# The second contraction of a two-layer interaction network on TensorE: its groups taken two chunks at a time, three results to a PSUM bank

### What is the reference?

```python
x = x_emb                                   # (512, 39, 16) float32: batch, fields, width
for W in (W0, W1):                          # (128, 39*39) and (128, 128*39)
    last = x.shape[1]
    inter = (x[:, :, None, :] * x_emb[:, None, :, :]).reshape(B, last * F, D)
    x = jnp.einsum('bid,hi->bhd', inter, W)
    outs.append(x.sum(axis=-1))
return jnp.concatenate(outs, axis=-1)       # (512, 256)
```

### What does the change do?

`groups(c, pair)` becomes `groups_of_two(pair)`, called in every odd chunk for the two chunks before the last one, and once in the tail. Its eight groups go out in three stages: three groups into p_acc 0 and 1, three into 2 and 3, two into p_acc 0 and the bank of out_acc 0 (at the last pair x1_acc 1). The third stage waits for the first copy of the same pair. ScalarE copies six parts for each pair. x1t is doubled. At the start, chunk 0's loads, products and `pairs` come before chunk 1's; in the tail, two p parts and a W1 piece change places; squares are rounded in chunks 2, 4, 8 and 10.

```diff
+P_PARTS = 6
+SQUARED_AT = (2, 4, 8, 10)
-        x1t = sb("x1t", [P, CW])
+        x1t = sb("x1t", [P, 2, CW])
-        p_acc = [ps(f"p_acc{n}", [P, CW])[:, 0:2 * GW] for n in range(GROUPS)]
+        p_acc = [ps(f"p_acc{n}", [P, CW])[:, 0:3 * GW] for n in range(4)]
+        out_acc0 = ps("out_acc0", [P, CW])
+        def p_part(pair, n):
+            last, half = n // 2, n % 2
+            spare = (out_acc0 if pair + 1 < CHUNKS // 2 else x1_acc[1])[:, 0:2 * GW]
+            bank = p_acc[n] if n < 4 else (p_acc[0][:, 0:2 * GW], spare)[half]
+            return bank, range(3 * last, min(3 * last + 3, 2 * GROUPS)), half
...
             load_three(0)
             load_w0(0)
-            load_three(1)
             load_fourth(0)
             load_w0(1)
             load_w0(2)
+            load_three(1)
...
-            pool.wait_ge(w0_loaded[2], 16)
+            pool.wait_ge(first_loaded[1], 16)
...
             def turned_to_sbuf(c):
                 act.wait_ge(x1_turned, c + 1)
-                if c >= 1:
-                    act.wait_ge(p_done, GROUPS * c)
-                act.activation(x1t[:, :], turned[:, :], ACT.Copy).then_inc(turned_out, 1)
+                if c >= 2:
+                    act.wait_ge(p_done, P_PARTS * (c // 2))
+                act.activation(x1t[:, c % 2, :], turned[:, :], ACT.Copy).then_inc(turned_out, 1)
-            def p_to_sbuf(c, n):
...
+            def p_to_sbuf(pair):
+                for n in range(P_PARTS):
+                    bank, groups, half = p_part(pair, n)
+                    act.wait_ge(p_done, P_PARTS * pair + n + 1)
...
                 if c + 1 < CHUNKS:
                     high(c + 1, 0)
                     high(c + 1, 1)
-                turned_to_sbuf(c - 1)
-                if c == 2:
+                else:
+                    late_p_to_high(0)
+                    late_p_to_high(1)
+                if c == 3:
                     act.wait_ge(weights_low, 4)
                     act.wait_ge(step_done[1], WHOLE_PAIRS)
-                for g in range(GROUPS):
-                    p_to_sbuf(c - 2, g)
+                if c % 2 == 1:
+                    p_to_sbuf((c - 3) // 2)
+                turned_to_sbuf(c - 1)
                 if c + 2 == CHUNKS:
                     late_w1_to_high(0)
-                elif c + 1 == CHUNKS:
-                    late_w1_to_high(1)
-                if c % PER_PIECE == 2 and c // PER_PIECE + 1 < PIECES:
-                    square(c // PER_PIECE + 1)
-            late_p_to_high(0)
+                if c in SQUARED_AT:
+                    square(SQUARED_AT.index(c) + 1)
             x1_to_sbuf(CHUNKS - 1)
-            late_p_to_high(1)
-            for g in range(GROUPS):
-                p_to_sbuf(CHUNKS - 2, g)
+            late_w1_to_high(1)
             turned_to_sbuf(CHUNKS - 1)
             late_p_to_high(2)
             late_p_to_high(3)
             late_w1_to_high(2)
             late_p_to_high(4)
             late_p_to_high(5)
-            for g in range(GROUPS):
-                p_to_sbuf(CHUNKS - 1, g)
+            p_to_sbuf(CHUNKS // 2 - 1)
...
-            def groups(c, pair):
...
+            def groups_of_two(pair):
+                pe.wait_ge(turned_out, 2 * pair + 2)
+                pe.wait_ge(blocks_loaded[pair % 2], 16 * GROUP * (pair // 2 + 1))
+                if pair >= 1:
+                    pe.wait_ge(p_out, P_PARTS * pair)
+                for last in range(P_PARTS // 2):
+                    halves = [p_part(pair, 2 * last + half) for half in range(2)]
+                    if last == 2:
+                        pe.wait_ge(p_out, P_PARTS * pair + 1)
+                        if pair + 1 == CHUNKS // 2:
+                            pe.wait_ge(x1_out, CHUNKS)
+                    for at, g in enumerate(halves[0][1]):
+                        c, cols = 2 * pair + g // GROUPS, slice(g % GROUPS * P, (g % GROUPS + 1) * P)
+                        for bank, _, half in halves:
+                            rows = slice(half * P // 2, (half + 1) * P // 2)
+                            mm = pe.matmul(bank[:, at * GW:(at + 1) * GW], x1t[rows, c % 2, cols],
+                                           blocks[rows, :, c % SLOTS, g % GROUPS, :], start=True, stop=True)
+                            if at + 1 == len(halves[0][1]):
+                                mm.then_inc(p_done, 1)
...
             def layer1(h):
                 if h == 0:
                     pe.wait_ge(w1_loaded, 16 * W1_PARTS)
-                pe.wait_ge(p_out, GROUPS * CHUNKS // 2 * (h + 1))
+                pe.wait_ge(p_out, P_PARTS * (CHUNKS // 2 - 1 + h))
...
             pairs(0, 0)
-            pairs(1, 0)
             pairs(0, 1)
             pairs(0, 2)
+            pairs(1, 0)
             squares(0)
...
                 turn_x1(c - 1)
-                groups(c - 2, 0)
-                groups(c - 2, 2)
+                if c % 2 == 1:
+                    groups_of_two((c - 3) // 2)
                 pairs(c, 2)
                 squares(c)
-            groups(CHUNKS - 2, 0)
-            groups(CHUNKS - 2, 2)
             layer1(0)
             turn_x1(CHUNKS - 1)
             layer1_late(0)
             layer1_late(1)
-            groups(CHUNKS - 1, 0)
-            groups(CHUNKS - 1, 2)
+            groups_of_two(CHUNKS // 2 - 1)
```

More of the change, by code:

```diff
@@ L146, in build @@
         turned = ps("turned", [P, CW])
-        p_acc = [ps(f"p_acc{n}", [P, CW])[:, 0:2 * GW] for n in range(GROUPS)]
-        out_acc = [ps("out_acc0", [P, CW])[:, 0:HALF], x1_acc[0][:, 0:HALF]]
+        p_acc = [ps(f"p_acc{n}", [P, CW])[:, 0:3 * GW] for n in range(4)]
+        out_acc0 = ps("out_acc0", [P, CW])
+        out_acc = [out_acc0[:, 0:HALF], x1_acc[0][:, 0:HALF]]
         zeros_ready = sem("zeros_ready")
@@ L234, in fill_blocks @@
                 if pair >= 2:
-                    sp.wait_ge(p_done, GROUPS * 2 * (pair - 1))
+                    sp.wait_ge(p_done, P_PARTS * (pair - 1))
                 first = pair % 2 * 2
@@ L281, in _ @@
                     load_w1(c - 2)
-            sp.wait_ge(p_out, GROUPS * CHUNKS)
+            sp.wait_ge(p_out, P_PARTS * CHUNKS // 2)
             sp.dma_start(out[0:H, :], p[:, F, :]).then_inc(stored, 16)
@@ L357, in turned_to_sbuf @@
                 act.wait_ge(x1_turned, c + 1)
-                if c >= 1:
-                    act.wait_ge(p_done, GROUPS * c)
-                act.activation(x1t[:, :], turned[:, :], ACT.Copy).then_inc(turned_out, 1)
-            def p_to_sbuf(c, n):
[L363 to L367, removed]
+                if c >= 2:
[5 more added lines that the diff above has]
+                    act.wait_ge(p_done, P_PARTS * pair + n + 1)
+                    first = 2 * GROUPS * pair + groups.start
+                    to = p[:, :, first * GROUP:(first + len(groups)) * GROUP]\
+                        .rearrange("p j (g r b) -> p j g r b", r=2, b=IN_HALF)[:, :, :, half, :]
+                    act.activation(to, bank.rearrange("p (g b j) -> p j g b", j=FO, b=IN_HALF), ACT.Copy)\
+                        .then_inc(p_out, 1)
             def split_w0(part):
@@ L447, in _ @@
             late_p_to_high(5)
-            for g in range(GROUPS):
-                p_to_sbuf(CHUNKS - 1, g)
+            p_to_sbuf(CHUNKS // 2 - 1)
             for part in range(6, LATE_PARTS):
                 if part == LATE_HALF:
-                    act.wait_ge(p_out, GROUPS * CHUNKS)
+                    act.wait_ge(p_out, P_PARTS * CHUNKS // 2)
                 late_p_to_high(part)
@@ L531, in _ @@
             sum_w0(0)
-            product(1, 0)
             product(0, 1)
@@ L536, in _ @@
             sum_w0(2)
+            product(1, 0)
             product(1, 1)
@@ L563, in _ @@
                     low_squares(c // PER_PIECE)
-            late_w1_to_low(1)
             late_p_to_low(0)
             late_p_to_low(1)
+            late_w1_to_low(1)
             late_p_to_low(2)
```

### What did one profiled run look like?

How to read it: one execution, slowest core, us unless ns; L and a number is a source line. 1 busy time by engine, 2 the same in 40 slices (tenths; PEclk the granted TensorE clock), 3 DMA queues, 4 the chain that set the end, 5 groups by cost and what they waited for, 6 DMA issues and landing times.

```text
span 149.2 us, 2264 instructions
## 1 busy us (share of the span) xinstructions
PE 143.2 (96%) x823; PEld 104.8 (70%) x823; DVE 123.9 (83%) x117; ACT 99.7 (67%) x169; POOL 27.5 (18%) x53
## 2 busy tenths in 40 slices
PE   6989999999999999999999999999999799999993
PEld 3234446668687767868786776778677699999992
DVE  3477879799999999998999999999863799999500
ACT  3104255777788895698849599685949999985301
POOL 8001045310441404405043040312000000000000
PEclk9999999999999999999999999999999999999999
DMA  4999989796968769684958868224000001000101
GB/s 153 348 357 320 357 344 287 242 311 178 293 208 315 209 277 289 205 329 119 354 156 308 275 192 321 103 62 134 0 0 2 0 4 70 0 4 0 35 0 35
DMA packets 9994, 26.85 MB, mean 180 GB/s; under 512 B 2732, under 2 KB 5804, under 8 KB 8192
## 3 DMA queue, kind: packets, MB, share of 16 engines
q1 hardware_dynamic: 7568, 22.31, 44.6%
q0 software_dynamic: 2416, 4.41, 9.4%
HBM read 23.09 MB, written 0.52 MB: 158 GB/s over the span
## 4 chain that ended last, share of the span: by engine, by line
PE 88%; DMA 4%; DVE 3%; ACT 2%; issue 1%; SPq 1%; ACTq 0%
PE x_acc L588 21%; PE p_acc L641 13%; PE x_acc L603 8%; PE x_acc L602 8%; PE x_acc L601 8%; PE turned L627 4%; DMA x_in<-x_rows 4%; PE x_acc L617 3%; PE out_acc L662 3%; PE x_acc L664 3%; PE x_acc L663 3%; PE x_acc L662 3%; PE out_acc L663 3%; PE out_acc L664 3%; DVE w_low L518 1%; ACT p L366 1%
## 5 line engine op out<-in xcount | busy, mean ns | idle before, releaser
L475 DVE TENSOR_TENSOR z<-x_in 128x1024 f32<-128x1024 f32 x31 | 37.7, 1223 | 6.6 <-DMA x_in<-x_rows 3.3
L343 ACT ACTIVATE z_high<-z 128x1024 fp32r<-128x1024 f32 x26 | 27.5, 1057 | 19.7 <-DVE z L475 19.5
L480 DVE TENSOR_TENSOR z_low<-z,z_high 128x1024 fp32r<-128x1024 f32 x26 | 31.4, 1222 | 0.0
L311 POOL DMA_DIRECT2D s_tile<-sq_high x28 | 14.2, 514 | 65.1 <-PE x_acc L617 30.6
L588 PE MATMUL x_acc<-z_whole,w_whole 128*128 128x512 f32 x50 | 25.5, 621 | 0.0
L366 ACT ACTIVATE p<-p_acc 128x320 f32<-128x320 f32 x64 | 22.7, 453 | 0.0
L523 DVE TENSOR_TENSOR p_low<-p,late 128x1024 fp32r<-128x1024 f32 x18 | 21.0, 1220 | 1.6 <-ACT late L400 1.5
L641 PE MATMUL p_acc<-blocks,x1t 64*128 64x160 f32 x256 | 21.7, 309 | 0.0
L603 PE MATMUL x_acc<-z_high,w_low 128*128 128x512 f32 x52 | 20.4, 392 | 0.0
L602 PE MATMUL x_acc<-z_low,w_high 128*128 128x512 f32 x52 | 20.4, 391 | 0.0
L601 PE MATMUL x_acc<-z_high,w_high 128*128 128x512 f32 x52 | 20.3, 390 | 0.0
(11 more groups left out here) (64 smaller groups left out, 208.8 us busy)
## 6 DMA issues: line engine op xcount, KB each, us to landing
x_in<-x_rows SPq DMA_DIRECT2D x14, 1024.0 KB, 5.7
w_in<-w SPq DMA_DIRECT2D x13, 192.0 KB, 6.3
s_tile<-sq_high POOLq DMA_DIRECT2D x28, 72.0 KB, 2.2
x_in<-x_rows SPq DMA_DIRECT2D x2, 768.0 KB, 5.5
blocks<-x_groups SPq DMA_DIRECT2D x64, 20.0 KB, 2.5
x_sq<-x_squares POOLq DMA_DIRECT2D x5, 256.0 KB, 6.6
s_tile<-sq_low POOLq DMA_DIRECT2D x14, 72.0 KB, 5.1
landed<-w SPq DMA_DIRECT2D x2, 256.0 KB, 6.2
```

Source lines behind the costliest of these rows:

```text
L343: act.activation(z_high[:, tiles, :], z[:, tiles, :], ACT.Copy).then_inc(high_done[s], 1)
L475: dve.tensor_tensor(to, second, first, ALU.mult).then_inc(product_done[s], 1)
L480: dve.tensor_tensor(z_low[:, tiles, :], z[:, tiles, :], z_high[:, tiles, :].bitcast(F32), ALU.subtract).then_inc(low_done[s], 1)
```

### How long did it take before?

| what | value |
|---|---|
| time, median of 3 runs | 151.03 us (150.72 to 151.19) |
| the profiled execution: its time, its span | 151.3 us, 149.2 us |
| busy: TensorE, VectorE, ScalarE | 143.2 us (96%), 123.9 us (83%), 99.7 us (67%) |
| busy from 91 to 104 us: TensorE, VectorE, ScalarE | 13.00, 12.89, 9.34 us |
| one product of 128x1024 on VectorE (L475) | 1223 ns |
| one z_low of 128x1024 on VectorE (L480) | 1222 ns |
| one sixth_low of 128x512 on VectorE (L485) | 0.69 us |
| one p copy of 128x320 on ScalarE (L366) | 453 ns |
| TensorE's waits for VectorE in the first 10 us, after its start | 0.6 and 0.2 us |

### Faster or slower?

Slower: a run takes 10.9% more time than it did.

| | before | after |
|---|---|---|
| time, median | 151.0 us (150.72 to 151.19, four runs) | 167.47 us (166.94 to 168.48, four runs) |
| ratio to before, 95% interval | 1 | 1.109 (1.1058 to 1.1122) |
| span of the profiled execution (its time) | 149.2 us (151.3) | 165.7 us (167.77) |
| start of chunk 3's `pairs` | 27.89 us | 29.45 us |
| from there to the start of chunk 15's `pairs` | 78.50 us | 90.33 us |

The change costs 16.5 us of span: 1.6 up to chunk 3, 11.8 in the six pairs of chunks 3 to 14, 3.1 in chunk 15 and the tail. The work in the loop is the same, twelve runs of groups before and six double runs after. But one run of groups, 1.28 us, has moved from ahead of chunk 3 to behind the start of chunk 15, so that for the same work the start lost about 2.9 us and the tail about 1.8.

A forecast was written before the change was run, and what follows sets the result against it. TensorE was taken to bound the loop, VectorE close behind (13.00 and 12.89 busy of 13 us). Six pairs of chunks add 13 us and the ends net about +1 us, giving 164.8 us, range 157.5 to 168.

The forecast's parts named there:

- The main cause: In the loop, the third stage waits for ScalarE's copy behind the second `high`, holding TensorE until 6.2 us into odd chunks.
- The even chunks and VectorE's lead: Even chunks lose their groups, the second `high` slips about 1 us, TensorE is held until 7.2 us: stall about 2.1 us.
- the carrying of one chunk's stall to all six: In the loop, two chunks take 15.3 us, 2.2 more than before; six such pairs add 13 us.
- The start: At the start of the kernel, earlier loads give back at most the 0.8 us of waits there.
- The tail: In the tail, copies come 3.0 us after the groups start, so the last run stalls for about 2 us.
- a joint: Where two runs of groups are joined, each joint saves an estimated 0.2 us of filling and draining.
- The other side: ScalarE is free when the first stage ends, nothing stalls, eight joints and start save 2.4 us: 148.6 us; faster: chance 0.04.

### Why was the prediction right in direction, and what was mis-sized?

**The main cause was the one forecast.** Three results share a PSUM bank, so the third stage of each double run of groups reuses a bank and waits for its copy. ScalarE has that copy behind the second `high` (its rounding of the products) of the next chunk, which itself waits for a VectorE product. The trace after shows eight such waits, 11.2 us in all, against none before. With the first copy alone moved ahead of the second `high`, two chunks took 13.4 us instead of 15.05 and the kernel 158.25 us instead of 167.47. That is 9.2 of the 16.5 us; with the tail's copy moved up and the start put back as well it took 153.02.

The Trainium skill ("PSUM — Partial Sum Buffer", Engine vs sequencer instructions) says that ScalarE's queue is strictly first in, first out. The trace agrees: ScalarE stood idle for 0.68 us in chunk 13 ahead of the second `high`, and the copy that TensorE needed came only after it.

**The even chunks and VectorE's lead.** The forecast was that even chunks without groups take VectorE's lead, so that TensorE is held until 7.2 us into every odd chunk, a stall of 2.1 us, and two chunks take 15.3 us. They took 15.05 in the mean. The rows were those of chunk 13, and there the term was right: release 7.3 us into the chunk, a stall of 2.0 us. But in chunk 13 VectorE rounds squares too, an instruction of 0.68 us just ahead of the products, and that is so in only two of the six odd chunks. In chunk 11 the release came at 6.7 and the stall was 1.4 us; in chunk 3 it was 1.0.

```profile
96.36 0.40 PE L660 MATMUL p_acc<-blocks,x1t 64*128 64x160 f32 x1 [1.39 <-ACT p L382]
...
106.56 0.68 DVE L504 TENSOR_TENSOR sq_low<-sq,sq_high 128x512 fp32r<-128x512 f32 x1
```

The step that was over-sized is the carrying of one chunk's stall to all six. Six pairs of chunks cost 11.8 us, not 13, and about 0.7 of that was the clock.

**The start was forecast with the wrong sign.** It was to give back up to 0.8 us, the waits of chunks 0 and 1 for VectorE; it cost 1.6 by chunk 3. Those waits did not go: chunk 0's `pairs` started at 7.07 us (6.97 before) after a wait of 1.20, and chunk 1's waited 0.34. Besides, GpSimd's load of the squares was tied to chunk 1's x, which is now loaded after W0. It was issued at 12.10 instead of 11.55 us, ScalarE began to square it at 19.59 instead of 18.33, and the squares of chunk 2 stood ready at 28.86 instead of 27.55. TensorE got there earlier, without chunk 2's groups, and waited 2.6 us. With the old start order and the old tie put back that wait was 1.0 us; the two were not put back one by one.

```profile
12.10 0.71 POOL L309 DMA_DIRECT2D x_sq<-x_squares  x1 [8.24 <-DMA x_in<-x_rows]
...
28.86 0.80 PE L630 MATMUL x_acc<-s_tile,w_high 128*128 128x512 f32 x1 [2.59 <-DMA s_tile<-sq_low]
```

**The clock was not in the sum.** After the wait of 2.6 us the granted clock was 0.50, the 1.2 GHz level, and six matmuls started 0.43 us apart instead of 0.23: 1.2 us. The stall for the copy in the same chunk was 0.4 us shorter than in the next odd chunk (1.0 against 1.4), and the pair of chunks took 15.43 us against 14.74 for the next: 0.7 more. After the tail's wait of 1.73 us it was 0.70 in the mean over 5.7 us: the first of three matmuls of a late field started 4.46 us apart over eight fields, where 8 x 0.36 = 2.9 is usual, which is another 1.6. With the old start order put back, the same tail had the same wait without a fall of the clock and took 1.5 us less. The Trainium skill ("TensorE: Matmul & The Clock Gate", What's actually happening) says that the half-rate clock is the default and that activity lifts it. The trace agrees as far as both falls come after a wait. But a wait did not always bring a fall: waits of up to 2.0 us in the loop of the changed kernel left the clock at 1.00, and so did a wait of 2.58 us for the same squares at the start, in the kernel with only the first copy moved. So a stall had a price beyond its length in some executions, and the runs show no fixed rule for when.

**The tail.** A stall of 2 us was forecast, and 1.73 came. The rest of the 3.1 us was not in the sum: 0.28 of waiting in chunk 15, the 1.6 of clock, and about 1.3 for the one run of groups more that now falls behind the start of chunk 15 (64 matmuls instead of 48). Against them, TensorE's way from the start of `layer1` to the first late part took 1.65 us instead of 3.29, as its two waits there (0.22 and 0.87) are gone. That adds up to 3.3.

**Why the total came out in the range.** Start and tail together cost 4.7 us where about 1 was forecast, and the loop 11.8 where 13 was forecast. The two misses offset each other in part, which is luck: the total of 167.47 lies 2.7 above the 164.8 forecast, inside the range of 157.5 to 168.

**What a joint is worth.** Two runs of groups joined into one save a joint, the change from other matmuls to groups and back. 0.2 us was the estimate; a double run without a wait took 2.48 us against 2 x 1.28, so a joint saves 0.08. The other side, eight joints without a stall at 148.6 us, was not reached: with the long stalls gone the kernel stood at 153.02, 1.1% above before (0.6 to 1.6%). VectorE is nearly as loaded as TensorE, and with groups in every second chunk only TensorE has 0.16 to 0.42 us of waits in two chunks that it did not have before. That residue was read from the traces of that run, and was not taken apart further.

### What carries over to other kernels?

Where a matmul waits for a copy of the same batch, look at what stands ahead of that copy in the copying engine's order: the wait is as long as the slowest thing there, here a round through VectorE. When two engines are both near 100% busy, batching the work of one to save its overhead bunches its load, and the other's slack is spent (here read from traces, not tested by a run of its own); sum the overhead saved first (here 0.08 us a joint). When loads are reordered, follow each wait that is moved to a different load to its last consumer, since a load off the critical path can become its head.

### What did the runs show of the hardware that was not expected?

TensorE's granted clock fell to the 1.2 GHz level after single waits of 1.73 us (the tail, in three traces of four with this wait), 2.03 us (loop, with the old start order, both times) and 2.59 us (start, after), though it was busy right up to them. The matmuls slowed at once or within 1.6 us of the end of the wait. Waits of like length left it at 2.4 GHz elsewhere: 1.73 us in the tail with the old start order, 1.39 and 2.00 us in the loop of after, and 2.58 us at the start with only the first copy moved. With the first copies moved up in loop and tail and the start put back, and no wait over 0.94 us after the start, it stayed at 1.00 in all four runs, and their spread was 0.24 us instead of 1.5.
